# First norm of tiles 1 and 2 in the step ahead of their own, in a fused mixer and attention kernel on one core

**Profiler page.** The page is one execution under the profiler, slowest core; times in us unless marked ns, Lnnn a source line. Parts: engine busy times, 40 slices in busy tenths (PEclk is TensorE's granted clock), DMA queues, the critical chain, the costliest instruction groups (busy, mean ns, idle before and its releaser), DMA issues.

```text
span 1592.5 us, 30582 instructions
## 1 busy us (share of the span) xinstructions
PE 1541.5 (97%) x8510; PEld 982.8 (62%) x8510; DVE 1409.8 (89%) x4695; ACT 1345.6 (84%) x2858; POOL 1380.8 (87%) x1638
## 2 busy tenths in 40 slices
PE   1899999999999999999999999999999999999998
PEld 1677777777436777777544677777767777763332
DVE  6689999988998999988899999998888888868998
ACT  2799999999668999999866999999999999975664
POOL 0699999999799999999888999999999999975997
PEclk9899999999999999999999999999999999999999
DMA  8300000000163000000036100000000000000323
GB/s 318 135 1 1 1 2 1 1 1 1 65 228 132 1 1 1 1 1 1 1 140 231 54 1 1 1 1 2 1 1 1 1 1 1 1 1 27 133 107 159
DMA packets 13221, 70.23 MB, mean 44 GB/s; under 512 B 1664, under 2 KB 3072, under 8 KB 6144
## 3 DMA queue, kind: packets, MB, share of 16 engines
q1 hardware_dynamic: 12048, 67.61, 11.3%
q10 hardware_dynamic: 1008, 0.70, 0.1%
HBM read 34.74 MB, written 33.55 MB: 43 GB/s over the span
## 4 chain that ended last, share of the span: by engine, by line
PE 86%; POOL 8%; DVE 2%; issue 2%; ACT 1%; DMA 1%; SPq 0%; POOLq 0%; DVEq 0%; ACTq 0%
PE bank L402 28%; PE bank L349 14%; PE bank L345 13%; PE bank L391 9%; PE bank L392 9%; PE bank L393 9%; PE bank L557 3%; POOL xs L961 3%; POOL ev L1015 3%; POOL o L1025 1%; DVE gn_in L1051 1%; DMA xs<-x 1%; DVE rec L1233 1%; DVE halves L1098 0%; SPq L277 0%
## 5 line engine op out<-in xcount | busy, mean ns | idle before, releaser
L912 POOL TENSOR_TENSOR kk<-kk 128x512 f32<-128x512 f32 x512 | 532.3, 1040 | 57.0 <-ACT kk L759 56.8
L402 PE MATMUL bank<-kk,value_t 128*128 128x512 f32 x1024 | 522.6, 593 | 0.0
L759 ACT ACTIVATE kk<-bank,bias_kr 128x512 f32<-128x512 f32 x512 | 336.3, 681 | 8.5 <-PE bank L393 6.4
L391 PE MATMUL bank<-z_hi,wkr_hi 128*128 128x512 f32 x640 | 325.8, 509 | 0.7 <-DVE z_lo L1130 0.5
L392 PE MATMUL bank<-z_hi,wkr_lo 128*128 128x512 f32 x640 | 253.0, 395 | 0.0
L393 PE MATMUL bank<-z_lo,wkr_hi 128*128 128x512 f32 x640 | 252.3, 394 | 0.0
L940 POOL TENSOR_TENSOR rstd<-moment,minus_half 128x8 f32<-128x8 f32 x124 | 203.0, 1637 | 21.9 <-DVE moment L1109 21.4
L1233 DVE RECIPROCAL rec<-bank 128x512 f32<-128x512 f32 x64 | 214.4, 3350 | 2.8 <-PE bank L345 2.8
L738 ACT ACTIVATE normed<-t,shift,rstd 128x128 f32<-128x128 f32 x512 | 211.7, 503 | 2.6 <-POOL shift L955 2.5
L1187 DVE SCALAR_TENSOR_TENSOR bank<-th,bank 128x512 f32<-128x512 f32 x128 | 89.1, 696 | 125.7 <-PE bank L402 125.7
L349 PEld LDWEIGHTS bank<-cst,normed 128*128 128x128 f32 x1024 | 127.7, 141 | 90.7 <-issue 68.2
(11 more groups left out here) (105 smaller groups left out, 3341.8 us busy)
## 6 DMA issues: line engine op xcount, KB each, us to landing
out<-xs SPq DMA_DIRECT2D x30, 1024.0 KB, 3.9
xs<-x SPq DMA_DIRECT2D x24, 1024.0 KB, 4.8
xs<-x SPq DMA_DIRECT2D x15, 512.0 KB, 11.4
out<-xs SPq DMA_DIRECT2D x2, 512.0 KB, 2.6
out<-xs SPq DMA_DIRECT2D x4, 256.0 KB, 2.3
xs<-x SPq DMA_DIRECT2D x2, 256.0 KB, 9.2
key_t<-w_key_t ACTq DMA_DIRECT2D x1, 256.0 KB, 7.7
value_t<-w_value_t SPq DMA_DIRECT2D x1, 256.0 KB, 11.1
```

What stands on the lines that cost most here:

```text
L391: mm(dst, wkr_hi[:, w], z_hi[:, :], start=True, stop=False)
L402: mm(bank[5][:, :], value_t[:, piece(j)], kk[:, j * TILE:(j + 1) * TILE], start=(j == 0), stop=(j == HJ - 1)).then_inc(v_done, 1)
L759: f(kk[:, j * TILE:(j + 1) * TILE], bank[3 + j % 2][:, :], ACT.Relu, bias=bias_kr[:, j:j + 1]).then_inc(relu_ready, 1)
L912: tt(k, k, k, ALU.mult).then_inc(k_ready, 1)
```

**Old kernel.**

| | before |
|---|---|
| time, median of 3 runs | 1594.65 us (1594.58 to 1595.11) |
| profiled execution, its own time | 1594.5 us |
| its span in the profile | 1592.5 us |
| mean granted TensorE clock | 0.996 |
| PE (TensorE matmul) busy | 1541.5 us, 97% |
| DVE (VectorE) busy | 1409.8 us, 89% |
| POOL (GpSimd) busy | 1380.8 us, 87% |
| ACT (ScalarE) busy | 1345.6 us, 84% |
| chain that ended last | PE 86%, POOL 8%, DVE 2%, issue 2% |

**Reference program.**

```python
def _block(x, ...):
    t = x.reshape(b, c, h * w).transpose(0, 2, 1)
    t = _ln(t, ln0_g, ln0_b)
    y1 = _ln(t, ln1_g, ln1_b)
    att = jnp.einsum('btc,oc->bto', jax.nn.sigmoid(y1) * y1, W_out)
    t = t + att
    y2 = _ln(t, ln2_g, ln2_b)
    wht = jnp.einsum('btc,oc->bto', y2, W_whiten)
    k = jnp.square(jax.nn.relu(jnp.einsum('btc,hc->bth', wht, W_key)))
    kv = jnp.einsum('bth,ch->btc', k, W_value)
    r = jax.nn.sigmoid(jnp.einsum('btc,oc->bto', wht, W_recep))
    t = t + r * kv
...
x = x + _L0_conv_ref(_gn(x), ...)      # (4, 128, 128, 128)
# layer 1, IC = 64
q, k, v = Wq @ xf, Wk @ xf, Wv @ xf    # xf = _gn(x), pixels as columns
out = q * ((eB @ (exp(k) * v)) / (eB @ exp(k)))
x = x + Wm @ out
```

**Modification.**

- `filling` now holds for step 2 as well: SiLU stands ahead of the scaling in that step.
- `early(n)` holds for tiles 1 and 2. Their affine, transposes, statistics, moments, centring, power and scaling are issued one step ahead of the ordinary place; the addition that makes `t0` stays in its own step. Tile 1's transposed pixels lie in bank 6, all others in bank 0.
- In step 3 the power of tile 0's third norm is an instruction of four columns of its own, as the first norm of tile 2 has already had its own; `alone_before` and the waits on `rstd_ready` count accordingly.
- The transposes of tile 1's `t1` into bank 6 wait for the scaling of tile 1.

```diff
--- before.py
+++ after.py
@@ -210,7 +210,15 @@
 
         def filling(g):
 
-            return g in (3, 4)
+            return g in (2, 3, 4)
+
+        def early(n):
+
+            return n in (1, 2)
+
+        def pixel_bank(n):
+
+            return bank[6] if n == 1 else bank[0]
 
         def frozen_at(g, t):
 
@@ -225,7 +233,7 @@
         def alone_before(n):
 
             frozen = [g - 2 for g in range(ALL) if starts_layer_1(g)]
-            return sum(m < n for m in frozen + [ALL - 2, ALL - 1])
+            return sum(m < n for m in [0] + frozen + [ALL - 2, ALL - 1])
 
         def run(step, enter, layer_1):
 
@@ -406,12 +414,17 @@
 
                 if on(g, 1):
                     wait(pe, gx_ready, g)
-                    wait(pe, u_ready, g - 1)
-                    transpose_pieces(bank[0], gx).then_inc(pix_done, 1)
+                    if early(g - 1):
+                        wait(pe, u_ready, g - 2)
+                    else:
+                        wait(pe, u_ready, g - 1)
+                    transpose_pieces(pixel_bank(g - 1), gx).then_inc(pix_done, 1)
 
             def turned_t1(g):
 
                 if on(g, 3):
+                    if early(g - 2):
+                        wait(pe, u_ready, g - 1)
                     wait(pe, tanh_ready, g - 4)
                     wait(pe, t1_ready, g - 2)
                     transpose_pieces(bank[6], t1).then_inc(tback_done, 1)
@@ -428,8 +441,11 @@
                 n1, n2, n3, n4, n5 = (g - i for i in range(1, 6))
                 behind = behind_layer_1(g)
                 pairs_done = (g // TILES) * PAIRS
+                if not behind and not early(n1):
+                    pixels(g)
+                if early(g):
+                    pixels(g + 1)
                 if not behind:
-                    pixels(g)
                     values(n5, 1)
                     turned_t1(g)
                     if norm_at(g, 1):
@@ -765,7 +781,7 @@
                 wait(act, centred, n + 1)
                 wait(act, rstd_ready[0], n + 1)
                 for q in range(PIECES):
-                    last = f(u0[:, piece(q)], bank[0][:, piece(q)], ACT.Copy, scale=rstd[0][:, q:q + 1])
+                    last = f(u0[:, piece(q)], pixel_bank(n)[:, piece(q)], ACT.Copy, scale=rstd[0][:, q:q + 1])
                 last.then_inc(u_ready, 1)
 
             def silu(n):
@@ -785,16 +801,23 @@
                     relu(n4, 1)
                     if filling(g):
                         silu(n2)
-                    if on(g, 1):
+                    if on(g, 1) and not early(n1):
                         scaled(n1)
+                    if g == 1:
+                        input_affine(2)
+                        scaled(1)
+                    if g == 2:
+                        scaled(2)
                     if on(g, 2) and not filling(g):
                         silu(n2)
                     norm(2, n3)
                 if norm_at(g, 2) and norm_at(g, 2)[1]:
                     scale_weights(norm_at(g, 2)[0])
                 relu(n4, 2)
-                if on(g, 0) and not starts_layer_1(g):
+                if on(g, 0) and not starts_layer_1(g) and not early(g):
                     input_affine(g)
+                if g == 0:
+                    input_affine(1)
                 if starts_layer_1(g):
                     relu(n4, 3)
                 if on(g, 3):
@@ -973,17 +996,19 @@
                     square(n5, 2)
                     second_norm(n2)
                     square(n5, 3)
-                    powers(n3, n1)
+                    powers(n3, -1 if early(n1) else n1)
                     square(n4, 0)
                 if norm_at(g, 1):
                     gain_of(*norm_at(g, 1))
                 if not behind:
-                    third_shift(n3, n1 >= ALL)
+                    third_shift(n3, n1 >= ALL or n3 == 0)
                 if on(g, 1):
                     wait(pool, t1_ready, n1 - 1)
                     wait(pool, u_ready, n1 + 1)
                     pieces = [a[:, :].rearrange("p (q c) -> p q c", q=PIECES) for a in (t0[n1 % 2], u0)]
                     tt(*pieces, b_row[:, :].unsqueeze(1).to_broadcast([C, PIECES, C]), ALU.add).then_inc(t0_ready, 1)
+                if early(g):
+                    powers(-1, g)
                 square(n4, 1)
                 if behind:
                     add_half(g // TILES - 1, PAIRS - 1, 0, e[0])
@@ -1147,6 +1172,15 @@
                             dve.wait_ge(x_loaded, (b * CHUNKS + k // (TILES // CHUNKS) + 1) * 16)
                         v.bn_stats(gn_in[:, k * 6:(k + 1) * 6], tile_at((b + 1) * TILES + k)).then_inc(in_stats, 1)
 
+            def centre(n):
+
+                wait(dve, moment_ready[0], n + 1)
+                for q in range(PIECES):
+                    x = pixel_bank(n)[:, piece(q)]
+                    last = v.scalar_tensor_tensor(out=x, in0=x, scalar=moment[0][:, 2 * q:2 * q + 1],
+                                                  in1=g_row[:, :], op0=ALU.subtract, op1=ALU.mult)
+                last.then_inc(centred, 1)
+
             def step(g):
 
                 n1, n2, n3, n4, n5 = (g - i for i in range(1, 6))
@@ -1158,21 +1192,23 @@
                 if not behind:
                     third_stats(n3)
                     low(n4)
-                if on(g, 1):
+                if on(g, 1) and not early(n1):
                     wait(dve, pix_done, n1 + 1)
                     halves_of(0, n1, bank[0])
                 if not behind:
                     moments(2, n3)
-                moments(0, n1)
+                if not early(n1):
+                    moments(0, n1)
                 if not behind:
                     residual(n3)
-                if on(g, 1):
-                    wait(dve, moment_ready[0], n1 + 1)
-                    for q in range(PIECES):
-                        x = bank[0][:, piece(q)]
-                        last = v.scalar_tensor_tensor(out=x, in0=x, scalar=moment[0][:, 2 * q:2 * q + 1],
-                                                      in1=g_row[:, :], op0=ALU.subtract, op1=ALU.mult)
-                    last.then_inc(centred, 1)
+                if on(g, 1) and not early(n1):
+                    centre(n1)
+                if early(g):
+                    wait(dve, pix_done, g + 1)
+                    halves_of(0, g, pixel_bank(g))
+                    wait(dve, rstd_ready[0], g)
+                    moments(0, g)
+                    centre(g)
                 if behind:
                     residual(n3)
                 next_stats(g)
```

**Estimate beforehand.** TensorE was taken as the limit from about 68 us, and one chain of tile 0 through all engines before. 2.64 us less about 0.3 us gave 2.3 us: 1594.65 - 2.3 = 1592.35 us, forecast 1592.3, range 1590.6 to 1594.3.

**After the run.** Change in run time: -0.24%.

| | before | after |
|---|---|---|
| time, median of 10 runs | 1594.72 us (1593.28 to 1595.12) | 1590.35 us (1590.21 to 1590.97) |
| profiled execution, its own time | 1594.5 us | 1590.7 us |
| its span | 1592.5 us | 1588.9 us |
| mean granted TensorE clock in it | 0.996 | 0.999 |
| PE busy | 1541.5 us | 1540.2 us |

The ratio after to before is 0.9976, with a 95% interval of 0.9967 to 0.9984: the changed kernel is 2.6 to 5.3 us faster. Of the 10 runs of before three took 1593.28 to 1593.72 us and seven 1594.58 to 1595.12 us; those of after do not fall apart in this way. So the size of the gain depends on how many runs of before are of the longer kind: in the larger comparison behind the experiments, 31 runs of before had a median of 1593.56 us.

The account below looks back on a forecast made before the run.

Parts of the forecast that it names:

- The change acts on the head: Before steady work: an earlier first keys product, 55.3 instead of 57.63 us, is carried by saturated TensorE to the end.
- Three pieces of tile 2 leave the path: Step where tile 0 leaves W_out: statistics 0.88, half the power 0.62 and scaling 1.14 us leave tile 0's path, 2.64 us.
- About 0.3 us comes back: Ahead of the keys: tile 1's W_out product ends last before tile 0's transposes, and its sum's statistics precede the low part.
- What moves ahead falls into idle time: VectorE idled 2.56 us before tile 0's sum statistics; tile 1's work takes about 2.4 us there; GpSimd and ScalarE have room.
- The clock is a doubt, both ways: Granted clock 0.50 from 52 to 60 us: unchanged rise loses 1.2 us of gain; no drop adds over 1 us.
- within 0.2%: Whole kernel: time after the change within 0.2% of before, chance 0.76.
- faster: Whole kernel: time after the change lower by over 0.2%, chance 0.18.
- The slower outcome: Ahead of the keys: thinner TensorE activity keeps the clock low a further step, some 6 us lost; slower had chance 0.06.

**Why the prediction named the right pieces and came out too small.**

**What happened.** The changed kernel took 1590.35 us against 1594.72 us, 0.24% less. Two causes show in the traces. First, and mainly, with tile 2's first norm out of step 3 (the step in which tile 0 takes its third norm) the first keys product, with which steady work begins, starts 2.55 us earlier at equal granted clock: 24.57 us after the first affine (ScalarE's affine of tile 0, where the pipeline begins) instead of 27.12 us, and of that 2.44 us are still there at the last reciprocal of the kernel. Second, the traced execution of before also had TensorE's granted clock at 0.50 from about 51.4 to 61.3 us, and its matmuls came to full pace later; a second trace of that same program, with the granted clock at 1.00 there, ends 1.20 us earlier. The two terms are the two parts of the 3.64 us between the first traces of the two kernels, from the affine to the last reciprocal (1550.36 - 1546.72 us).

**Where the first term lies.** Starts in us after the first affine, from the traces; "tile 2's addition" is GpSimd's addition behind tile 2's first norm, "pair" is the time from the first keys product to the transposes behind the second, "end" the last reciprocal:

| kernel | tile 2's addition | first keys | pair | end |
|---|---|---|---|---|
| before, granted clock 0.50 in 52 to 60 us | 22.20 | 27.02 | 2.69 | 1550.36 |
| before, 1.00 there | 22.30 | 27.12 | 1.46 | 1549.16 |
| after | 19.74 | 24.57 | 1.98 | 1546.72 |
| tile 1 alone ahead | 22.35 | 27.17 | 2.70 | 1550.08 |
| after, tile 2's scaling put back | 21.00 | 25.82 | 1.47 | 1547.57 |
| before, TensorE's gaps filled | 21.96 | 26.77 | 1.48 | 1548.79 |
| after, TensorE's gaps filled | 19.73 | 24.55 | 1.48 | 1546.34 |

In all seven the keys start 4.81 to 4.83 us after the start of that addition. In the first trace of before the chain that ended last runs through it, from the power over tile 2's scaling to the low part of the keys input:

```profile
49.77 1.65 POOL rstd L940
51.53 1.15 ACT u L768 x4
52.81 1.27 POOL t_even L986
...
56.02 0.87 DVE halves L1098 x4
56.89 0.60 DVE z_lo L1130
```

VectorE in the changed kernel shows what stands behind the addition, without a gap behind the first line:

```profile
51.72 0.87 DVE L1123 BATCH_NORM_STATS2 halves<-t_even 128x6 f32<-128x128 f32 x4 [2.22 <-POOL t_even L1009]
52.62 0.40 DVE L1134 BATCH_NORM_AGGREGATE moment<-halves 128x2 f32<-128x9 f32 x4
52.94 0.65 DVE L1143 TENSOR_TENSOR t<-bank,t_odd 128x512 f32<-128x512 f32 x1
53.63 0.87 DVE L1123 BATCH_NORM_STATS2 halves<-t 128x6 f32<-128x128 f32 x4
54.41 0.68 DVE L1155 TENSOR_TENSOR z_lo<-bank,z_hi 128x512 fp32r<-128x512 f32 x1
```

VectorE waits 2.22 us for the addition and then takes, in its program order, the statistics and moments of tile 2's sum, `t1` of tile 1 and its statistics, and only then the low part of tile 0's keys input, whose high part ScalarE had finished at 54.18 us. That low part ended at 55.09 us, 0.15 us ahead of the keys. In this one trace TensorE ends just as late: it is busy without a gap from tile 1's W_out product at 50.65 us to the keys, and the profile's chain runs through it.

```profile
53.34 1.06 PE L357 MATMUL bank<-cst,gx 128*128 128x128 f32 x4
...
54.19 1.06 PE L357 MATMUL bank<-cst,t 128*128 128x128 f32 x4
```

With the gaps filled in the changed kernel these matmuls run at full pace, TensorE stands idle for 0.87 us ahead of the keys, and the keys start 24.55 us after the affine instead of 24.57 us. So the addition sets their start, though in the changed kernel's first trace TensorE at half pace ends at the same moment. No variant moved the addition alone; with tile 2's scaling alone put back, it started 1.26 us later and the keys 1.25 us later.

**Step by step.**

- *The change acts on the head, and a saturated TensorE carries what it gains to the end.* Right. PE is busy without idle from 68 us to the attention stage in both kernels, and 2.44 us of the 2.55 us are there at the end.
- *Three pieces of tile 2 leave the path: 0.88 us of statistics, 0.62 us of power, 1.14 us of scaling, 2.64 us in sum.* The sizes of the pieces were right and their sum nearly so, but the path was put down to tile 0's third norm. The scaling was tried by itself, the statistics and the power were not. By that path the gain would have been 2.11 us: the norm starts 19.82 us after the affine instead of 21.93 us, as the two small operations of its shift, hidden behind tile 2's scaling before, now stand there instead. The path that decides goes through tile 2's addition. On it the power starts 0.87 us earlier, is 0.63 us shorter, and the addition starts 0.44 us behind its end instead of 1.40 us with the scaling between: 0.87 + 0.63 + 0.96 = 2.46 us.
- *About 0.3 us comes back through tile 1's W_out product.* It does hold back tile 0's transposes (52.48 us, with their input ready at 52.14 us), but that costs nothing at the keys: with the gaps filled, where this product took 1.13 us instead of 2.05 us, the transposes start 0.3 us earlier against the affine and the keys only 0.02 us. The 2.3 us forecast for the keys was 2.45 us against the first trace of before and 2.55 us against the second.
- *What moves ahead falls into idle time.* Right but for 0.17 us of delay at the statistics of tile 0's sum. With tile 1 alone ahead the keys start at 27.17 us: the idle time takes tile 1's work, and nothing is gained by that alone.
- *The clock is a doubt, both ways, and has no term in the likeliest case.* This is the step that failed, beside the path named above. The prediction named both outcomes, 1.2 us lost or over 1 us added, and took zero as the likeliest. The granted clock that it had read, 0.50 from 52 to 60 us, stood for a cost that could vanish; it did, and it was worth 1.20 us. With the term, 1594.65 - 2.44 - 1.20 = 1591.0 us, still 0.66 us above the median. The forecast of 1592.3 us was 1.95 us too high, the median lies 0.25 us under the low end of the range (1590.6 us), and "within 0.2%", held to be likeliest, lost to "faster".
- *The slower outcome, the clock staying low for a further step, near 1598.3 us.* It did not come: in the changed kernel the granted clock was 1.00 in 52 to 60 us, and no timed run had a mean below 0.999.

**What the granted clock stands for here.** TensorE did not slow down when it fell. In that trace of before the eight W_out matmuls of tile 0 took 2.08 us at 44.52 us, granted 1.00, and those of tile 1 2.04 us at 51.44 us, across the fall; the next eight took 1.05 us at 62.81 us. So the matmuls ran at half pace before and after the fall, and what differs between the traces is when full pace comes. By the starts of the keys products, 0.43 us apart at half pace and 0.23 us at full pace, it comes at about 61.6 us there, ahead of the keys at 57.67 us in the second trace of before, and at about 56.5 us in the changed kernel.

**What the late pace hangs on.** In the changed kernel and both of its variants that keep tile 2's statistics and power ahead (scaling put back, gaps filled), 0 of 30 timed runs have a mean granted clock under 0.998. Of the kernel before 8 of 31 have, with a median of 1594.68 us against 1593.46 us of the other 23; with tile 1 alone ahead 7 of 10, with the gaps filled in the kernel before 7 of 10. So the lowered mean clock goes with tile 2's norm in step 3 and comes in a part of the runs. The Trainium skill ("TensorE: Matmul & The Clock Gate", Part 1) says that the block that watches TensorE samples freely and does not start with the kernel, so that one kernel shows different cold stretches from run to run. By that rule two executions of one program may differ, and the two traces of before do. That the denser TensorE of the changed head is the reason was not shown: with the gaps of the kernel before filled, TensorE was denser but still idle from 40 to 42 us, and in that trace the granted clock stood at 0.50 from 44 to 46 us.

**What stays open.** At equal granted clock the medians differ by 1593.46 - 1590.35 = 3.1 us (from two comparisons), the traces by 2.44 us. Part of it is which executions were traced: the changed kernel's took 1590.7 us, 0.35 us above its median, that of before 1593.42 us, at its median. The rest is open. The mean granted clock does not tell all: with tile 1 alone ahead, a trace with a granted clock of 1.00 in 52 to 60 us still has the slow pair of 2.70 us and ends 0.92 us behind the second trace of before, and with tile 2's scaling put back four of 10 runs have spans 0.9 us or more above the other six at no lower mean clock. Why the changed kernel shows no such longer runs, with spans of 1588.4 to 1589.2 us in all 10, stays open too.

**What to carry to other kernels.**

In a pipeline's filling phase the tile that enters later can decide the start of steady work: find what ends last at the first saturated instruction, and follow it back through each engine's program order, not through one tile's data. Move the later tile's work ahead of the instruction it delays, into idle time that is already there; moving only the tile in between gained nothing here. When a profiled stretch before the change has a lowered granted clock, treat it as a term with a price and a chance, and take a second trace of the same kernel to price it.

**What was unexpected of the hardware.**

- The same program, traced twice, had a granted clock of 0.50 and of 1.00 in the window from 52 to 60 us, and ended 1.20 us apart.
- A granted clock of 1.00 in the profile did not mean full pace here. In the second trace of before the eight W_out matmuls at 44.45 us took 2.08 us with the window from 40 to 48 us at 1.00, and 1.05 us at 61.04 us. With tile 1 alone ahead the pair of keys took 2.70 us in a window granted 1.00, the same as 2.69 us in one granted 0.50. The Trainium skill ("TensorE: Matmul & The Clock Gate", Part 1) warns that the clock-gate events in a trace have been seen to be unreliable. In these traces the spacing of the matmuls is the better witness.
- Slower keys did not always cost time. The pair of keys at 1.98 us in the changed kernel and at 1.46 us in the second trace of before led to the same start of the transposes behind tile 1's third norm (6.41 and 6.40 us after the keys), since they waited for ScalarE there (0.83 and 1.28 us); at 2.69 us it was 7.32 us.
